# Expert layers of a two-MoE block: token rows loaded in 32-column pieces and turned by VectorE, six output banks, weight copies ahead of the sends

## The chip, the cores and the metric

One core of one Trainium2 chip runs the whole kernel in one launch. The metric is the device time of one execution in microseconds (us); of several runs the median is taken. The core's engines are TensorE (PE: matmuls, with PEld for its weight loads), VectorE (DVE), ScalarE (ACT), GpSimd (POOL) and SyncE (SP, which here only issues DMAs). Each runs its own instructions in order; between engines there are semaphores only.

## The reference

8192 tokens of 256 channels pass three layers: a mixture-of-experts layer, a recurrent mixing layer, and the same mixture-of-experts layer again with the same weights. The change touches the expert layers only. One of them computes

```
logits = layernorm(x) @ router_w.T + router_b        # 16 experts, the best 2 of each token
slot   = expert * 1280 + position among the tokens that chose the expert   # dropped from 1280 on
h      = gelu(packed[e] @ w1[e] + b1[e])             # packed: [16, 1280, 256], w1: [256, 1024]
y      = h @ w2[e] + b2[e]                           # w2: [1024, 256]
x      = x + 0.5 * sum over the 2 choices of gate * y
```

All of it is float32. To keep float32's accuracy the kernel splits each operand of the expert matmuls in a high part (rounded to the fast matmul type fp32r) and a low part (the rest), and adds three products.

## The kernel before

The program is a row of stages with a barrier between: `constants`, `route` (logits, slots; each token's row of 260 numbers, 256 channels and 4 of bookkeeping, is scattered to its slots in HBM), `experts` ("a", tiles ae_...), `mix_and_route`, `experts` ("b", tiles be_...), `finish`. The two `experts` stages are the same function.

**Tiling.** An expert's 1280 slots are five units (m = 0 to 4) of 256 slots, in three blocks of 512, 512 and 256. The 1024 hidden channels are eight chunks of 128. So an expert is 24 chunks, numbered 0 to 23: 0 to 7 for units 0 and 1, 8 to 15 for units 2 and 3, and 16 to 23, half as wide, for unit 4. The experts run in a hardware loop of two per turn (u = 0, 1); the first and the last turn are written out.

**Weights.** An expert's w1 and w2 come in four parts of 512 KB (k = 0, 1 of w1, 2 and 3 of w2) through two staging buffers. GpSimd rounds a part to its high half (`weights_high`, L685), VectorE subtracts to get the low half (`weights_low`, L736). While expert e is computed, e + 1's parts arrive. Part k + 2 may be loaded when part k's low half is made.

**TensorE** (`step`, L645): for chunk c first `up(c)` (L609, six matmuls into one of two PSUM banks pH), then `down(c - 2)` (L634 and L636, into four PSUM banks pO, one for 128 slots), and in chunks 2 and 4 of a block `turn` (L591): four 128x128 transposes of a unit's rows, into PSUM, for the block that follows.

**ScalarE** (L674): two GELU passes over pH per chunk, one in float32 (h) and one rounded (hT high). It may start chunk c when chunk c - 2 has been split.

**VectorE** goes through this order in each expert: `split_h(c)` (L764, hidden low half) in every chunk; ahead of it in chunks 1, 9 and 17 `out` (L779, L782: bias and the two halves of the product, from PSUM) of units 4 (of the expert before), 0 and 1, 2 and 3; behind it `split_x` (L747 to L758: high half, low half, gate and token numbers of a unit) of unit 2 in chunk 3, unit 3 in chunk 5, unit 4 in chunk 11, and of the next expert's units 0 and 1 in chunks 19 and 21; and `weights_low` of the next expert's parts 0 to 3 in chunks 4, 7, 12 and 15. The last operation of `split_x` frees the row buffer. Its gate operation (L753) overwrites what the send of the same unit of the expert before still reads, and waits for that (`stored`).

**GpSimd** in each expert: `send` (L692 gate factor, L700 two accumulating scatters to HBM) of the expert before's unit 4; the copies of parts 0 and 1 of the next expert; sends of units 0 and 1; copies of parts 2 and 3; sends of units 2 and 3.

**SP** in each expert, each line behind its own wait:

```
weights(part 0); bias; load(unit 2); load(unit 3)        # of the next expert; a load waits until
weights(part 1); weights(part 2); load(unit 4)           #   split_x of the same unit now in the buffer
weights(part 3); load(unit 0), load(unit 1) of the expert after the next   # is done (xp_free)
```

`load` (L544) is one DMA of 256 rows of 1040 bytes.

Of the kernel before, what the change touches and what calls it, by code (L numbers as in the profile page):

```python
# [6 lines left out]
U32 = mybir.dt.uint32  # L7
ALU = mybir.AluOpType
# [3 lines left out]
P = 128  # L12
# [429 lines left out]
def experts(nc, S, tag):  # L442

    with ExitStack() as ctx:
# [21 lines left out]
        b2 = [sb(f"b2_{u}", [P, D]) for u in range(2)]  # L466
        xp = [sb(f"xp{m}", [P, 2, ROW]) for m in range(UNITS)]
        xT = [[sb(f"xT{r}{k}", [P, DC, FULL], F32R) for k in "hl"] for r in range(2)]
# [4 lines left out]
        gate = [sb(f"gate{m}", [P, 2]) for m in range(UNITS)]  # L473
        pT = [ps(f"pT{r}", [P, DC, BS]) for r in range(2)]
        pH = [ps(f"pH{r}", [P, FULL]) for r in range(2)]
        pO = ps("pO", [P, 4, 2 * D])

# [21 lines left out]
        w2_d = S.w2.rearrange("e (c p) d -> e p c d", p=P)  # L499
        xp_d = S.slots[tag].rearrange("(n q p) d -> n p q d", p=P, q=2)  # L500

# [28 lines left out]
        with nc.Block() as block:  # L530
            @block.sync
            def _(sp):
# [7 lines left out]
                def load(i, u, m):  # L540
                    n = i * NU + (u * UNITS + m)
                    if due(n - UNITS + 1):
                        sp.wait_ge(xp_free, n - UNITS + 1)
                    sp.dma_start(xp[m][:, :, :], xp_d[n]).then_inc(xp_loaded[m], 16)  # L544

# [37 lines left out]
            def _(pe):  # L583
                def turn(i, u, m):
                    n = u * UNITS + m
                    pe.wait_ge(xp_loaded[m], i * 32 + (u * 16 + 16))
                    if due(i * NU + n - 1):
                        pe.wait_ge(xT_ready, i * NU + n - 1)
                    for q in range(2):
                        for k in range(DC):  # L590
                            t = pe.transpose(pT[n % 2][:, k, q * P:(q + 1) * P], xp[m][:, q, k * P:(k + 1) * P],  # L591
                                             S.ident[:, :])
                    t.then_inc(turned, 1)

                passes = [(HI, HI), (HI, LO), (LO, HI)]
# [19 lines left out]
                def emptied(u, b, j):  # L615

                    m = 2 * b + j
                    if b == 0:
                        return u * UNITS - 1 - j
                    return u * UNITS + m - 2  # L620

                def down(i, c):
# [7 lines left out]
                    for q in range(SIZES[b] // P):  # L630
                        if f == 0 and q % 2 == 0 and due(ii * NU + emptied(u, b, q // 2) + 1):
                            pe.wait_ge(out_ready, ii * NU + emptied(u, b, q // 2) + 1)
                        ts = slice(q * P, (q + 1) * P)
                        pe.matmul(pO[:, q, :], hT[s][HI][:, ts], w2[u][:, f, :, :].rearrange("p s d -> p (s d)"),  # L634
                                  start=(f == 0), stop=(f == FC - 1), skip_group_check=True)
                        t = pe.matmul(pO[:, q, 0:D], hT[s][LO][:, ts], w2[u][:, f, HI, :],  # L636
                                      start=False, stop=(f == FC - 1), skip_group_check=True)
# [4 lines left out]
                for m in units(0):  # L642
                    turn(0, 0, m)

                def step(i, first, last):  # L645
                    for c in range(NCH):
                        u, b, f = place(c)
                        up(i, c)
                        if not first or c >= LAG:
                            down(i, c - LAG)  # L650
                        u1, b1, over = after(u, b)
                        if f in (2, 4) and not (over and last):
                            j = f // 2 - 1
                            if j < len(units(b1)):
                                turn(i + 1 if over else i, u1, units(b1)[j])
# [25 lines left out]
            def _(pool):  # L681
# [25 lines left out]
                def step(i, first, last):  # L707
                    for u in range(2):
# [24 lines left out]
            def _(dve):  # L733
# [5 lines left out]
                def split_x(i, u, m):  # L739
                    n = u * UNITS + m  # L740
                    b = m // 2
                    r = (u * BLOCKS + b) % 2
                    ts = slice(m % 2 * BS, m % 2 * BS + BS)
                    dve.wait_ge(turned, i * NU + n + 1)
                    if m % 2 == 0 and due(i * NCH + (u * BLOCKS + b - 1) * FC):
                        dve.wait_ge(up_full, i * NCH + (u * BLOCKS + b - 1) * FC)
                    dve.tensor_copy(xT[r][HI][:, :, ts], pT[n % 2][:, :, :]).then_inc(xT_high, 1)  # L747
                    dve.wait_ge(xT_high, i * NU + n + 1)
                    dve.tensor_tensor(xT[r][LO][:, :, ts], pT[n % 2][:, :, :], xT[r][HI][:, :, ts],  # L749
                                      ALU.subtract).then_inc(xT_ready, 1)  # L750
                    if due(n + i * NU - UNITS + 1):
                        dve.wait_ge(stored[m], i * 64 + u * 32)
                    dve.scalar_tensor_tensor(out=gate[m][:, :], in0=xp[m][:, :, FIRST],  # L753
                                             scalar=S.iota_f[:, bass.ds(i * 2 + u, 1)], in1=xp[m][:, :, GATE01],
                                             op0=ALU.is_equal, op1=ALU.mult).then_inc(gate_part, 1)
                    dve.tensor_copy(to[m][:, :], xp[m][:, :, TOKEN].bitcast(U32))
                    dve.wait_ge(gate_part, i * NU + n + 1)
                    dve.tensor_tensor(gate[m][:, :], gate[m][:, :], xp[m][:, :, GATE1], ALU.add).then_inc(xp_free, 1)  # L758

# [7 lines left out]
                def out(i, u, m):  # L767
# [8 lines left out]
                    if m == 0:  # L776
                        dve.wait_ge(b2_loaded[u], i * 16 + 16)
                    banks = slice(2 * (m % 2), 2 * (m % 2) + 2)
                    dve.tensor_tensor(ob[m][:, :, :], pO[:, banks, D:2 * D],  # L779
                                      b2[u][:, :].unsqueeze(1).to_broadcast([P, 2, D]), ALU.add).then_inc(out_part, 1)  # L780
                    dve.wait_ge(out_part, n + 1)
                    dve.tensor_tensor(ob[m][:, :, :], pO[:, banks, 0:D], ob[m][:, :, :],  # L782
                                      ALU.add).then_inc(out_ready, 1)
# [1305 lines left out]
```

## Time and profile before

| | us |
|---|---|
| median of 3 runs (3336.36 to 3340.76) | 3338.8 |
| the profiled execution | 3340.38 |
| its span, first to last instruction | 3338.3 |
| TensorE busy | 2910.9 (87%) |
| VectorE busy | 1988.8 (60%) |
| GpSimd busy | 1700.8 (51%) |
| ScalarE busy | 1336.6 (40%) |

The profile is one execution. A line of it names engine, source line, operation, and tiles as out<-in (buffer numbers left out), with its count, shapes and times; an arrow in brackets says what ended the idle time before it. Matmuls are pipelined, so durations overlap and starts are the better measure. The first expert stage lies between 289 and 1283 us of the span, the second between 2305 and 3310.

### The profile page before, as it was taken

What the parts mean: (1) busy time and instruction counts of PE and PEld (TensorE: products, weight loads), DVE (VectorE), ACT (ScalarE), POOL (GpSimd) and SP (SyncE); (2) the same over time, 40 slices, a digit from 0 to 9 for tenths busy, and PEclk for the clock granted to TensorE, in tenths of its full rate; (3) what the DMA queues carried; (4) which work ended last, traced back from release to release, by engine and by line L of the source; (5) the groups of instructions that cost most, each with busy time, mean ns of one, the idle gap of its engine ahead of it and who ended that gap; (6) DMA issues with size and microseconds to landing.
All of it is one profiled execution on the core that took longest, in us unless ns stands there. A gap on an engine that the chain in (4) does not pass through costs nothing. (4 is left out here: it accounts for less than half of the span.)

```text
span 3338.3 us, 63192 instructions
## 1 busy us (share of the span) xinstructions
PE 2910.9 (87%) x22656; PEld 2346.5 (70%) x22656; DVE 1988.8 (60%) x4415; ACT 1336.6 (40%) x2281; POOL 1700.8 (51%) x1510
## 2 busy tenths in 40 slices
PE   4454999999999995899999999975999999999994
PEld 4443888888888883466666666664888888888883
DVE  4343555655655653578888888653565556555552
ACT  3341444444444441344444444321444444444442
POOL 2553454445444543356676677643454554554543
PEclk9999999999999997899999999866999999999997
DMA  9813343333333325501111111002333333343334
GB/s 308 281 68 99 75 86 82 74 88 80 78 81 74 82 48 157 162 15 40 34 46 35 45 37 43 33 31 91 89 75 88 74 79 80 74 85 77 77 63 117
DMA packets 232330, 279.72 MB, mean 84 GB/s; under 512 B 18839, under 2 KB 215771, under 8 KB 232000
## 3 DMA queue, kind: packets, MB, share of 16 engines
q1 hardware_dynamic: 173760, 203.16, 20.1%
q0 software_dynamic: 58368, 73.84, 13.0%
q8 instruction: 130, 2.13, 0.3%
q14 instruction: 72, 0.59, 0.1%
HBM read 141.13 MB, written 146.41 MB: 86 GB/s over the span
## 5 line engine op out<-in xcount | busy, mean ns | idle before, releaser
L674 ACT ACTIVATE be_h<-be_pH,b 128x512 f32<-128x512 f32 (+1 forms) x384 | 236.9, 617 | 540.7 <-PE be_pH L609 484.9
L674 ACT ACTIVATE ae_h<-ae_pH,b 128x512 f32<-128x512 f32 (+1 forms) x384 | 236.8, 617 | 539.1 <-PE ae_pH L609 485.6
L700 POOL DMA_INDIRECT acc_b<-be_ob,be_to x160 | 254.3, 1589 | 94.1 <-POOL be_ob L692 66.7
L700 POOL DMA_INDIRECT acc_a<-ae_ob,ae_to x160 | 254.1, 1588 | 94.1 <-POOL ae_ob L692 66.7
L692 POOL TENSOR_SCALAR ae_ob<-ae_ob,ae_gate 128x256 f32<-128x256 f32 x160 | 173.9, 1187 | 250.4 <-DVE ae_ob L782 250.4
L692 POOL TENSOR_SCALAR be_ob<-be_ob,be_gate 128x256 f32<-128x256 f32 x160 | 173.9, 1185 | 243.2 <-DVE be_ob L782 243.2
L1414 POOL TENSOR_TENSOR m_xf<-m_tmp,m_xT 128x512 f32<-128x512 f32 x160 | 181.2, 1158 | 121.7 <-DVE m_tmp L1135 121.4
L434 POOL DMA_INDIRECT slots_a<-ar_row,ar_sidx x128 | 125.9, 984 | 155.5 <-issue 146.9
L1467 POOL DMA_INDIRECT slots_b<-m_row,m_sidx x128 | 152.8, 1194 | 84.1 <-issue 84.1
L1709 PEld LDWEIGHTS m_PP<-m_RP,m_KS 64*64 64x64 f32 x6656 | 122.4, 140 | 84.8 <-issue 83.7
L1709 PE MATMUL m_PP<-m_RP,m_KS 64*64 64x64 f32 x6656 | 137.3, 227 | 34.3 <-DVE m_A L1165 33.2
L764 DVE TENSOR_TENSOR ae_hT3l<-ae_h,ae_hT3h 128x512 fp32r<-128x512 f32 (+1 forms) x96 | 58.2, 606 | 162.4 <-ACT ae_hT3h L674 161.2
L764 DVE TENSOR_TENSOR be_hT3l<-be_h,be_hT3h 128x512 fp32r<-128x512 f32 (+1 forms) x96 | 58.2, 606 | 161.6 <-ACT be_hT3h L674 159.7
L1135 DVE SCALAR_TENSOR_TENSOR m_tmp<-m_B,m_ch,m_xx 128x512 f32<-128x512 f32 x160 | 112.0, 741 | 47.8 <-PE m_B L1799 40.2
L1178 DVE TENSOR_TENSOR m_RP<-m_RP,m_tot 128x512 f32<-128x512 f32 x96 | 82.1, 855 | 96.1 <-PE m_PP L1709 96.1
L634 PE MATMUL be_pO<-be_w,be_hT1h 128*128 128x512 f32 x320 | 118.7, 402 | 16.0 <-DVE be_hT1l L764 15.8
L634 PE MATMUL ae_pO<-ae_w,ae_hT1h 128*128 128x512 f32 x320 | 118.5, 401 | 16.0 <-DVE ae_hT1l L764 15.9
L634 PE MATMUL be_pO<-be_w,be_hT0h 128*128 128x512 f32 x320 | 121.9, 409 | 8.6 <-DVE be_ob L782 7.5
L634 PE MATMUL ae_pO<-ae_w,ae_hT0h 128*128 128x512 f32 x320 | 121.8, 409 | 7.8 <-DVE ae_ob L782 6.7
L634 PE MATMUL ae_pO<-ae_w,ae_hT3h 128*128 128x512 f32 x320 | 117.0, 396 | 0.1
L634 PE MATMUL be_pO<-be_w,be_hT3h 128*128 128x512 f32 x320 | 116.9, 396 | 0.1
L634 PE MATMUL be_pO<-be_w,be_hT2h 128*128 128x512 f32 x320 | 117.0, 396 | 0.0
(339 smaller groups left out, 9382.9 us busy)
## 6 DMA issues: line engine op xcount, KB each, us to landing
ae_stage<-in_w SPq DMA_DIRECT2D x64, 512.0 KB
be_stage<-in_w SPq DMA_DIRECT2D x64, 512.0 KB
slots_a<-empty SPq DMA_DIRECT2D x10, 2080.0 KB, 19.4
ae_xp<-slots_a SPq DMA_DIRECT2D x80, 260.0 KB
slots_b<-empty SPq DMA_DIRECT2D x10, 2080.0 KB, 19.0
be_xp<-slots_b SPq DMA_DIRECT2D x80, 260.0 KB
ar_xin<-in_x SPq DMA_DIRECT2D x16, 512.0 KB, 6.0
acc_a<-ar_xin SPq DMA_DIRECT2D x16, 512.0 KB
```

The lines of the kernel that those rows point to most:

```text
L434: pool.indirect_dma_start(S.slots[tag][:, :], bass.IndirectOffsetOnAxis(ap=sidx[u][:, q, k:k + 1], axis=0), row[u][:, q, :], None, bounds_ ...
L634: pe.matmul(pO[:, q, :], hT[s][HI][:, ts], w2[u][:, f, :, :].rearrange("p s d -> p (s d)"), start=(f == 0), stop=(f == FC - 1), skip_group ...
L674: t = act.activation(dst[:, 0:SIZES[b]], pH[c % 2][:, 0:SIZES[b]], ACT.Gelu, bias=S.b1[:, bass.ds(i * (2 * FC) + (u * FC + f), 1)])
L692: t = pool.tensor_scalar(ob[m][:, q, :], ob[m][:, q, :], gate[m][:, q:q + 1], None, ALU.mult)
L700: pool.indirect_dma_start(S.acc[tag][:, :], bass.IndirectOffsetOnAxis(ap=to[m][:, q:q + 1], axis=0), ob[m][:, q, :], None, bounds_check=T ...
L764: dve.tensor_tensor(hT[s][LO][:, 0:SIZES[b]], h32[c % 2][:, 0:SIZES[b]], hT[s][HI][:, 0:SIZES[b]], ALU.subtract).then_inc(h_split, 1)
L1135: drains(dve.scalar_tensor_tensor(out=tmp[m % TMP][:, :], in0=bank(f"M{m}", g)[:, :], scalar=ch[:, 1 + f, k:k + 1], in1=xx[:, k, :], op0=A ...
L1178: dve.tensor_tensor(rp[:, :, 1, :], rp[:, :, 1, :], pieces(l)[:, :, 0:1].to_broadcast([P, DC * GT >> (l + 1), 1 << l]), ALU.mult).then_inc ...
L1414: pool.tensor_tensor(xf[f][:, k, :], tmp[m % TMP][:, :], xT[g % 2][:, k, 1:GT + 1], ALU.add).then_inc(mixed, 1)
L1467: pool.indirect_dma_start(S.slots["b"][:, :], bass.IndirectOffsetOnAxis(ap=sidx[w][:, q, k:k + 1], axis=0), row[w][:, q, :], None, bounds_ ...
L1709: t = pe.matmul(PP[c * N:c * N + N, h, to], ks[rows, r, ts], rp[rows, r, ss], start=True, stop=True, skip_group_check=True)
```

## The change

- A unit's rows come in eight DMAs, each for 32 partitions and one of two channel halves: partition i takes, of eight rows 32 apart, 32 channels (128 bytes) each. A ninth DMA brings the four bookkeeping columns (`tail`). The unit's semaphore then counts nine DMAs.
- VectorE turns the unit with one instruction in blocks of 32x32, SBUF to SBUF (`x32`), in `split_x`, and takes high and low half from there. TensorE's `turn` and its two PSUM banks are gone.
- The two banks go to the outputs: three pairs `pO[0..2]`, units 0 to 4 in pairs 0, 1, 2, 0, 1. `down` waits for the unit that had the pair before.
- GpSimd copies all four weight parts before it sends units 0 to 3.

```diff
-        xp = [sb(f"xp{m}", [P, 2, ROW]) for m in range(UNITS)]
+        xq = [sb(f"xq{m}", [P, DC, BS]) for m in range(UNITS)]
+        tail = [sb(f"tail{m}", [P, 2, ROW - D]) for m in range(UNITS)]
+        x32 = [sb(f"x32_{r}", [P, DC, BS]) for r in range(2)]
...
-        pT = [ps(f"pT{r}", [P, DC, BS]) for r in range(2)]
         pH = [ps(f"pH{r}", [P, FULL]) for r in range(2)]
-        pO = ps("pO", [P, 4, 2 * D])
+        pO = [ps(f"pO{r}", [P, 2, 2 * D]) for r in range(3)]
+        HOME = (0, 1, 2, 0, 1)
...
+        xq_d = S.slots[tag].rearrange("(n b i) d -> n i b d", b=BS // BLK, i=BLK)
+        ARRIVED = 16 * (DC * P // BLK + 1)
...
-                    sp.dma_start(xp[m][:, :, :], xp_d[n]).then_inc(xp_loaded[m], 16)
+                    for j in range(P // BLK):
+                        for k in range(DC):
+                            cs = slice(k * P + j * BLK, k * P + j * BLK + BLK)
+                            sp.dma_start(xq[m][j * BLK:(j + 1) * BLK, k, :].rearrange("i (b d) -> i b d", d=BLK),
+                                         xq_d[n][:, :, cs]).then_inc(xp_loaded[m], 16)
+                    sp.dma_start(tail[m][:, :, :], tail_d[n][:, :, D:ROW]).then_inc(xp_loaded[m], 16)
...
-                        u1, b1, over = after(u, b)
-                        if f in (2, 4) and not (over and last):
-                            j = f // 2 - 1
-                            if j < len(units(b1)):
-                                turn(i + 1 if over else i, u1, units(b1)[j])
...
-                            for k in range(2):
+                            for k in range(4):
                                 weights_high(i1, u1, k)
                         for m in units(0):
                             send(i, u, m)
-                        if more:
-                            for k in range(2, 4):
-                                weights_high(i1, u1, k)
                         for m in units(1):
                             send(i, u, m)
...
+                    dve.wait_ge(xp_loaded[m], i * 2 * ARRIVED + (u + 1) * ARRIVED)
+                    if due(i * NU + n - 1):
+                        dve.wait_ge(xT_ready, i * NU + n - 1)
+                    dve.transpose(x32[n % 2][:, :, :].rearrange("p c t -> p (c t)"),
+                                  xq[m][:, :, :].rearrange("p c t -> p (c t)")).then_inc(turned, 1)
                     dve.wait_ge(turned, i * NU + n + 1)
...
-                    dve.tensor_copy(xT[r][HI][:, :, ts], pT[n % 2][:, :, :]).then_inc(xT_high, 1)
+                    dve.tensor_copy(xT[r][HI][:, :, ts], x32[n % 2][:, :, :]).then_inc(xT_high, 1)
```

## Rows read from the trace of the kernel before

**Rows 1.** Stage table of the long stretch of stage one: PE, PEld, DVE, ACT, POOL busy.

```profile
361.00:1277.00 916.00, 892.55 (x4867) 755.96 (x4866) 530.24 (x938) 405.37 (x722) 445.31 (x358) 1.00 0.36 76
```

**Rows 2.** Timeline at the ends of the first expert stage: start us, us, engine, line.

```profile
289.07 0.82 SPq L538 DMA_DIRECT2D ae_stage<-in_w  x2
...
299.96 0.79 PE L609 MATMUL ae_pH<-ae_xT0h,ae_w_0h 128*128 128x512 f32 x1 [3.31 <-DVE ae_xT0l L749]
...
1276.31 0.69 DVE L779 TENSOR_TENSOR ae_ob<-ae_pO,ae_b 128x512 f32<-128x512 f32 x1 [1.10 <-PE ae_pO L636]
```

**Rows 3.** Waits of TensorE in that stretch: us in total, times, longest us.

```profile
PE ae_pO L634 <- DVE ae_hT1l L764: 14.8, 14, 1.6
PE ae_pO L634 <- DVE ae_ob L782: 6.5, 30, 0.3
```

**Rows 4.** Timeline of TensorE around the turn of one unit.

```profile
612.86 0.60 PE L591 MATMUL ae_pT<-ident,ae_xp 128*128 128x128 f32 x4
613.22 0.48 PE L609 MATMUL ae_pH<-ae_xT1h,ae_w_1h 128*128 128x512 f32 x1
```

**Rows 5.** Waits of VectorE in the long stretch of stage one.

```profile
DVE ae_w L736 <- POOL ae_w L685: 64.9, 14, 5.2
```

**Rows 6.** Timeline of VectorE, chunks 5 to 15 of one expert (chunk 5 at 622.38).

```profile
622.38 0.69 DVE L764 TENSOR_TENSOR ae_hT1l<-ae_h,ae_hT1h 128x512 fp32r<-128x512 f32 x1 [1.40 <-ACT ae_hT1h L674]
622.99 0.68 DVE L747 CAST ae_xT0h<-ae_pT 128x512 fp32r<-128x512 f32 x1
623.71 0.69 DVE L749 TENSOR_TENSOR ae_xT0l<-ae_pT,ae_xT0h 128x512 fp32r<-128x512 f32 x1
...
624.57 0.16 DVE L758 TENSOR_TENSOR ae_gate<-ae_gate,ae_xp 128x2 f32<-128x2 f32 x1
...
630.12 1.23 DVE L736 TENSOR_TENSOR ae_w_0l<-ae_stage,ae_w_0h 128x1024 fp32r<-128x1024 f32 x1 [1.44 <-POOL ae_w_0h L685]
...
632.83 0.69 DVE L779 TENSOR_TENSOR ae_ob<-ae_pO,ae_b 128x512 f32<-128x512 f32 x1 [0.87 <-PE ae_pO L636]
...
635.48 0.89 DVE L764 TENSOR_TENSOR ae_hT1l<-ae_h,ae_hT1h 128x512 fp32r<-128x512 f32 x1
...
640.48 0.68 DVE L747 CAST ae_xT1h<-ae_pT 128x512 fp32r<-128x512 f32 x1
...
642.09 0.42 DVE L758 TENSOR_TENSOR ae_gate<-ae_gate,ae_xp 128x2 f32<-128x2 f32 x1
...
649.87 0.68 DVE L764 TENSOR_TENSOR ae_hT1l<-ae_h,ae_hT1h 128x512 fp32r<-128x512 f32 x1
...
652.05 0.69 DVE L764 TENSOR_TENSOR ae_hT3l<-ae_h,ae_hT3h 128x512 fp32r<-128x512 f32 x1 [0.90 <-ACT ae_hT3h L674]
```

**Rows 7.** Timeline of SP's queue: six 32-column strips loaded in the middle stage.

```profile
1294.90 3.19 SPq L1058 DMA_DIRECT2D m_maa_w<-in_maa_w  x6
```

**Rows 8.** Timeline of SP's queue in the same expert.

```profile
625.47 0.89 SPq L538 DMA_DIRECT2D ae_stage<-in_w  x2
642.69 0.37 SPq L544 DMA_DIRECT2D ae_xp<-slots_a  x1
643.17 0.41 SPq L538 DMA_DIRECT2D ae_stage<-in_w  x1
```

**Rows 9.** DMA view of 1299.4 to 1300.0, when the strips pass.

```profile
DMA packets 1044, 0.13 MB, mean 210 GB/s; under 512 B 1044, under 2 KB 1044, under 8 KB 1044
```

**Rows 10.** Timeline of GpSimd (POOL) in the same expert.

```profile
617.26 1.62 POOL L685 CAST ae_w_0h<-ae_stage 128x1024 fp32r<-128x1024 f32 x1
629.05 1.04 POOL L685 CAST ae_w_0h<-ae_stage 128x1024 fp32r<-128x1024 f32 x1 [10.17 <-DMA ae_stage<-in_w]
634.45 1.82 POOL L692 TENSOR_SCALAR ae_ob<-ae_ob,ae_gate 128x256 f32<-128x256 f32 x2 [4.36 <-DVE ae_ob L782]
...
640.07 2.41 POOL L692 TENSOR_SCALAR ae_ob<-ae_ob,ae_gate 128x256 f32<-128x256 f32 x2
...
646.26 2.60 POOL L685 CAST ae_w<-ae_stage 128x1024 fp32r<-128x1024 f32 x2
```

More of the change, by code:

```diff
@@ L499, in experts @@
         w2_d = S.w2.rearrange("e (c p) d -> e p c d", p=P)
-        xp_d = S.slots[tag].rearrange("(n q p) d -> n p q d", p=P, q=2)
+        tail_d = S.slots[tag].rearrange("(n q p) d -> n p q d", p=P, q=2)
+        BLK = 32
+        xq_d = S.slots[tag].rearrange("(n b i) d -> n i b d", b=BS // BLK, i=BLK)
+        ARRIVED = 16 * (DC * P // BLK + 1)
         def part(i, u, k):
@@ L583, in _ @@
             def _(pe):
[L584 to L593, printed above, removed]
                 passes = [(HI, HI), (HI, LO), (LO, HI)]
@@ L617, in emptied @@
                     m = 2 * b + j
-                    if b == 0:
-                        return u * UNITS - 1 - j
-                    return u * UNITS + m - 2
+                    before = [k for k in range(m) if HOME[k] == HOME[m]]
+                    if before:
+                        return u * UNITS + before[-1]
+                    return (u - 1) * UNITS + [k for k in range(UNITS) if HOME[k] == HOME[m]][-1]
                 def down(i, c):
@@ L633, in down @@
                         ts = slice(q * P, (q + 1) * P)
-                        pe.matmul(pO[:, q, :], hT[s][HI][:, ts], w2[u][:, f, :, :].rearrange("p s d -> p (s d)"),
+                        to = pO[HOME[2 * b + q // 2]]
+                        pe.matmul(to[:, q % 2, :], hT[s][HI][:, ts], w2[u][:, f, :, :].rearrange("p s d -> p (s d)"),
                                   start=(f == 0), stop=(f == FC - 1), skip_group_check=True)
-                        t = pe.matmul(pO[:, q, 0:D], hT[s][LO][:, ts], w2[u][:, f, HI, :],
+                        t = pe.matmul(to[:, q % 2, 0:D], hT[s][LO][:, ts], w2[u][:, f, HI, :],
                                       start=False, stop=(f == FC - 1), skip_group_check=True)
@@ L640, in down @@
                     t.then_inc(chunk_down, 1)
-                for m in units(0):
-                    turn(0, 0, m)
                 def step(i, first, last):
@@ L746, in split_x @@
                         dve.wait_ge(up_full, i * NCH + (u * BLOCKS + b - 1) * FC)
-                    dve.tensor_copy(xT[r][HI][:, :, ts], pT[n % 2][:, :, :]).then_inc(xT_high, 1)
+                    dve.tensor_copy(xT[r][HI][:, :, ts], x32[n % 2][:, :, :]).then_inc(xT_high, 1)
                     dve.wait_ge(xT_high, i * NU + n + 1)
-                    dve.tensor_tensor(xT[r][LO][:, :, ts], pT[n % 2][:, :, :], xT[r][HI][:, :, ts],
+                    dve.tensor_tensor(xT[r][LO][:, :, ts], x32[n % 2][:, :, :], xT[r][HI][:, :, ts],
                                       ALU.subtract).then_inc(xT_ready, 1)
@@ L752, in split_x @@
                         dve.wait_ge(stored[m], i * 64 + u * 32)
-                    dve.scalar_tensor_tensor(out=gate[m][:, :], in0=xp[m][:, :, FIRST],
-                                             scalar=S.iota_f[:, bass.ds(i * 2 + u, 1)], in1=xp[m][:, :, GATE01],
+                    dve.scalar_tensor_tensor(out=gate[m][:, :], in0=tail[m][:, :, FIRST - D],
+                                             scalar=S.iota_f[:, bass.ds(i * 2 + u, 1)], in1=tail[m][:, :, GATE01 - D],
                                              op0=ALU.is_equal, op1=ALU.mult).then_inc(gate_part, 1)
-                    dve.tensor_copy(to[m][:, :], xp[m][:, :, TOKEN].bitcast(U32))
+                    dve.tensor_copy(to[m][:, :], tail[m][:, :, TOKEN - D].bitcast(U32))
                     dve.wait_ge(gate_part, i * NU + n + 1)
-                    dve.tensor_tensor(gate[m][:, :], gate[m][:, :], xp[m][:, :, GATE1], ALU.add).then_inc(xp_free, 1)
+                    dve.tensor_tensor(gate[m][:, :], gate[m][:, :], tail[m][:, :, GATE1 - D], ALU.add).then_inc(xp_free, 1)
                 def split_h(i, c):
@@ L777, in out @@
                         dve.wait_ge(b2_loaded[u], i * 16 + 16)
-                    banks = slice(2 * (m % 2), 2 * (m % 2) + 2)
-                    dve.tensor_tensor(ob[m][:, :, :], pO[:, banks, D:2 * D],
+                    dve.tensor_tensor(ob[m][:, :, :], pO[HOME[m]][:, :, D:2 * D],
                                       b2[u][:, :].unsqueeze(1).to_broadcast([P, 2, D]), ALU.add).then_inc(out_part, 1)
                     dve.wait_ge(out_part, n + 1)
-                    dve.tensor_tensor(ob[m][:, :, :], pO[:, banks, 0:D], ob[m][:, :, :],
+                    dve.tensor_tensor(ob[m][:, :, :], pO[HOME[m]][:, :, 0:D], ob[m][:, :, :],
                                       ALU.add).then_inc(out_ready, 1)
```

## The prediction

> **What bounds the kernel now.** I read the stage table first: in the long stretch of the first expert stage TensorE is busy 892.55 of 916 us, and DMA engines and VectorE have room (36% and 530 us) [rows 1]. The second expert stage runs the same code. From its first matmul (299.96) to the last output sum (1276.31) the stage takes 976.35 us, 61.0 per expert [rows 2]. TensorE's list of waits then says what it lacks: 14.8 us for split hidden rows and 6.5 us for emptied banks, 1.4 per expert [rows 3]. In TensorE's timeline a turn of one unit holds it 0.36 us (612.86 to 613.22) [rows 4], 1.8 per expert for five units. So TensorE alone, with no turn and no wait, would need 61.0 - 1.8 - 1.4 = 57.8 us per expert. That is the floor the change can reach; the question is what else takes longer than 57.8 once it is made.
>
> **What leaves TensorE.** The turns: 5 x 0.36 per expert, 58 us in 32 experts. The waits: the fourteen of 14.8 us come where VectorE stands in chunk 12 for a weight copy that GpSimd makes only after two sends (VectorE's 64.9 us, 14 times [rows 5]); with the copies first they go. The bank waits (6.5 us) go too, but in chunk 17 VectorE's two output sums still stand ahead of the split that TensorE needs next, so part comes back there. Together at most 3.2 per expert, if nothing new is late.
>
> **What VectorE gets.** Per unit one 128x512 turn and a wait on itself. No such turn is in the trace. The nearest rows are the cast of the same shape, which with the wait on itself takes 0.72 start to start (622.99 to 623.71), and the split, 0.61 (622.38 to 622.99) [rows 6]. I take 0.72, with 0.61 and twice the cast (1.44) as ends. The Trainium skill (VectorE: DVE Perf Modes, The three transpose paths) gives 311 ns for 128x128 in bf16; four of these are an estimate of 1.24, which no row here shows, and by it the period below would be 1.0 longer. The cast from SBUF in place of PSUM I leave at 0.72; the lower end is half of it. VectorE's busy time (530 of 916) has room for all this; only its order matters, since every operation behind a wait stands still.
>
> **What SP and the DMA engines get.** Each unit is issued as nine DMAs in place of one, eight of 256 pieces of 128 bytes and one for the four last columns. Both halves of the price are in this trace, because the middle stage loads a weight matrix in six strips of just this shape. SP takes 3.19 us for the six, 0.53 each [rows 7]; single issues of the row loads are 0.37 long and 0.48 apart (642.69 to 643.17) [rows 8]. The DMA engines pass 1044 such packets in 0.6 us [rows 9], 256 in 0.15 us. So the bytes are cheap (nine DMAs: 1.3 us) and the issue is dear: 8 x 0.53 = 4.24 us more for each unit, on a queue where weights stand behind rows. Ends: 0.37 and 0.60 each. The Trainium skill (DMA: Bandwidth & Descriptors, Issuing engines are not separate DMA queues) says that the time to initiate a DMA is usually small relative to the DMA itself; here the rows have it the other way round, 0.53 against 0.15, and by the rule the eight would add only 1.2.
>
> **Who waits for that.** SP issues weight part 1 right behind the loads of units 2 and 3, and part 3 right behind unit 4. Unit 3's load may go when VectorE has split the unit before it in that buffer (chunk 5), unit 4's after chunk 11. GpSimd now makes all four copies before it sends anything, so its five sends start only when part 3 has come; and the next expert's first copy stands behind the fifth send. VectorE waits for that first copy in chunk 4, ahead of chunk 5. This closes a ring once per expert. Its pieces, in us:
> - five sends, one by one: 5.62 (634.45 to 640.07) and 6.19 (to 646.26), mean 5.9 [rows 10]: 29.5
> - copy of part 0: 1.62 (617.26) [rows 10]; VectorE's low half, 1.23 [rows 6]: 2.85
> - split of chunk 5, 0.61, then unit 3: now 1.74 (622.99 to 624.73), plus the turn 0.72 [rows 6]: 3.07
> - from unit 3 free to part 1 landed: now 624.73 to 629.05, 4.32 [rows 6, 10], plus 4.24: 8.56
> - copy of part 1 and low half: 629.05 to 630.12, plus 1.23 [rows 6, 10]: 2.30
> - split 8, two output sums (632.83 to 635.48), split 9 [rows 6]: 0.61 + 2.65 + 0.61 = 3.87
> - both GELU passes of chunk 11, which stand behind split 9: as in 650.55 to 652.05 [rows 6]: 1.50
> - split 11, 0.61, then unit 4: 2.03 (640.48 to 642.51) plus 0.72 [rows 6]: 3.36
> - unit 4 free to part 3 landed: 642.51 to 643.17 [rows 6, 8], plus 4.24, plus a landing of 3.58 (625.47 to 629.05) [rows 8, 10]: 8.48
> - copy of part 3, as 629.05's: 1.04
>
> The sum is 64.5 us, above 57.8 and above today's 61.0. So TensorE's relief is hidden: it stands some 6 us per expert, mostly where chunk 8's down matmuls wait for the split behind the low half of part 1. The ring of today has no such length, since the sends of units 0 and 1 go out before parts 2 and 3 are copied.
>
> **Sum for the time.** Start of a stage: SP issues 68 DMAs before the second expert's part 0 (2 weights, 18 row pieces, 2, 27, 1 bias, 18), 68 x 0.53 = 36.0 from 289.07 [rows 2, 7], 325.1; it lands at 328.7. The ring without its sends (35.0) brings the first part 3 to 363.7. Fourteen more rings end at 363.7 + 14 x 64.5 = 1266.7. Behind the last copy come eight half chunks (4 of 20 full ones, 11.6) and the last expert, which waits for no weights (57.8): 1336.1, against 1276.3 now. That is +59.8 in each of two stages, +120 on the profiled execution's 3340.4: 3460. The median of the runs is 1.6 below it: **3458 us**. One us more or less in the ring is worth 28 us.
>
> The ends of the ring: issue spacing 0.37 to 0.60 (sixteen extra issues: -2.6, +1.1), sends 5.62 or 6.19 (-1.4, +1.5), turns (-0.2, +1.4), casts from SBUF (-0.7), copies at 1.62 each while VectorE is busy (+1.2). Not all fall on one side; half of either sum gives 62.1 to 67.1, 3390 to 3531.
>
> **Rivals.**
> 1. *The ring does not close, the kernel gets faster.* If the eight extra issues cost their data only (8 x 0.15 = 1.2 in place of 4.24), the ring is 64.5 - 2 x 3.04 = 58.4, just over TensorE's 57.8. Fifteen experts gain 2.6 and the last one 3.2, 42 per stage: 3340 - 84 - 2 = 3254. The point from which it decides is an issue spacing of 0.31 (64.5 - 16 x 0.22 = 61.0). This is what the skill's rule named above would make of the time. For it: SP is idle most of an expert. Against it: no issue of rows or strips was under 0.37. Between spacings of 0.15 and 0.31 it gives 3254 to about 3325. Chance 0.18.
> 2. *GpSimd slower than now.* Turns and casts now read SBUF on VectorE while GpSimd sends and copies. With every send at 6.19 and the copies of parts 1 and 3 at 1.62, the ring is 64.5 + 1.45 + 1.16 = 67.1: +73, 3531. For it: today's copies take 1.62 when they overlap other work and 1.04 when not [rows 10]. Against: half of the sends already show 5.62 beside a busy VectorE. Chance 0.14.
> 3. *The ring comes out at today's period.* Spacing 0.40 and sends of 5.7 make 64.5 - 2.1 - 1.0 = 61.4; with the slower start and the faster last expert the time is within a few us of 3339. Chance 0.06.
> 4. *The copies do not come first in effect* (a copy put earlier in GpSimd's program that stands waiting for its part is no earlier). This is half of the forecast itself: parts 0 to 2 are earlier, part 3 is not, and all sends stand behind it.
>
> **How the numbers follow.** Forecast 0.62, rivals 1 to 3 0.18, 0.14 and 0.06. The forecast's own range is 3390 to 3531. I give 3290 to 3530: it leaves out half of rival 1 (0.09) and half of rival 2 (0.07). About 0.2% (7 us) is what a measurement of this kernel can tell from no change. Faster 0.18, same 0.06, slower 0.76.
>
> **What would show it.** In the profile of the changed kernel: SP's row loads in runs of nine, 0.5 apart; the weight issue behind unit 3 some 4 us later after its unit is free; GpSimd standing for the staged part 3 while output sums are ready, then five sends without a gap and the first copy right behind; VectorE waiting for the copies of parts 0 and 1 (now short) and no longer for part 2; TensorE idle in front of the down matmuls of chunk 8; 64 to 65 us between equal points of two experts; perhaps a gate operation of unit 1 waiting for its own store, which now comes late. The forecast is wrong if issues come under 0.4 apart, if part 3 lands before unit 0's output is ready, or if TensorE still has no wait over 2 us.

## The result, and the profile after

The changed kernel takes 3638.7 us (median of 8 runs, 3633.2 to 3640.8) against 3340.0 of the kernel before: 1.0892 times as long, 95% interval 1.088 to 1.0904. The direction was forecast, the size was not: +119 us were forecast, +299 came, and 3639 lies above the range's 3530. First the busy times from the head of the page, then the stage table from the first part 3 on (us; PE, PEld, DVE, ACT, POOL busy; clock; DMA share; GB/s).

```profile
PE 2948.1 (81%) x22016; PEld 2352.4 (65%) x22016; DVE 2068.7 (57%) x4575; ACT 1337.8 (37%) x2281; POOL 1783.4 (49%) x1510
```

```profile
366.00:1400.00 1034.00, 900.82 (x4475) 750.15 (x4474) 557.17 (x1004) 396.95 (x708) 484.24 (x358) 0.93 0.40 68
```

TensorE was busy for 97% of the long stretch [rows 1] and is now for 87% of it. The granted clock is 0.93 where it was 1.00. In that stretch these are TensorE's two longest waits, and VectorE's for GpSimd and for a store (us, times, longest):

```profile
PE ae_pO L635 <- DVE ae_hT0l L759: 78.1, 29, 6.2
PE ae_pO L635 <- DVE ae_hT2l L759: 44.0, 15, 3.6
```

```profile
DVE ae_w_0l L726 <- POOL ae_w_0h L678: 77.2, 13, 9.2
DVE ae_gate L748 <- DMA acc_a<-ae_ob,ae_to: 71.5, 30, 4.7
DVE ae_w_1l L726 <- POOL ae_w_1h L678: 68.9, 12, 8.6
DVE ae_w L726 <- POOL ae_w L678: 13.1, 12, 1.8
```

The waits of before [rows 3, 5] are gone or small: VectorE's for parts 2 and 3 fell from 64.9 to 13.1 us. In their place stand the waits for parts 0 and 1 (77.2 and 68.9 us in even and odd experts, 12.6 and 13.3 before), and TensorE's for the split of chunk 8 (hT0l) behind them. TensorE's second row (hT2l) is the split of chunk 22, which on VectorE stands behind a gate operation that waits for its own store; in TensorE's timeline:

```profile
667.17 0.50 PE L635 MATMUL ae_pO<-ae_w,ae_hT2h 128*128 128x512 f32 x1 [2.80 <-DVE ae_hT2l L759]
```

One ring of the prediction, in GpSimd's, SP's and VectorE's timelines (start, us, engine, line, and in brackets the idle time before and what ended it):

```profile
649.70 2.90 POOL L685 TENSOR_SCALAR ae_ob<-ae_ob,ae_gate 128x256 f32<-128x256 f32 x2
...
656.42 3.07 POOL L685 TENSOR_SCALAR ae_ob<-ae_ob,ae_gate 128x256 f32<-128x256 f32 x2
...
663.30 2.39 POOL L685 TENSOR_SCALAR ae_ob<-ae_ob,ae_gate 128x256 f32<-128x256 f32 x2
...
669.47 2.41 POOL L685 TENSOR_SCALAR ae_ob<-ae_ob,ae_gate 128x256 f32<-128x256 f32 x2
...
675.68 2.39 POOL L685 TENSOR_SCALAR ae_ob<-ae_ob,ae_gate 128x256 f32<-128x256 f32 x2
...
681.05 1.56 POOL L693 DMA_INDIRECT acc_a<-ae_ob,ae_to  x1 [0.30 <-issue]
682.05 1.61 POOL L678 CAST ae_w_0h<-ae_stage 128x1024 fp32r<-128x1024 f32 x1
696.20 1.04 POOL L678 CAST ae_w_0h<-ae_stage 128x1024 fp32r<-128x1024 f32 x1 [12.54 <-DMA ae_stage<-in_w]
697.62 1.78 POOL L678 CAST ae_w<-ae_stage 128x1024 fp32r<-128x1024 f32 x1 [0.38 <-DMA ae_stage<-in_w]
718.33 1.04 POOL L678 CAST ae_w<-ae_stage 128x1024 fp32r<-128x1024 f32 x1 [18.92 <-DMA ae_stage<-in_w]
719.35 3.32 POOL L685 TENSOR_SCALAR ae_ob<-ae_ob,ae_gate 128x256 f32<-128x256 f32 x2
```

```profile
687.85 3.85 SPq L552 DMA_DIRECT2D ae_xq<-slots_a  x8
...
692.56 0.92 SPq L543 DMA_DIRECT2D ae_stage<-in_w  x2
710.00 3.82 SPq L552 DMA_DIRECT2D ae_xq<-slots_a  x8
...
714.50 0.41 SPq L543 DMA_DIRECT2D ae_stage<-in_w  x1
```

```profile
656.42 0.70 DVE L737 STREAM_TRANSPOSE ae_x<-ae_xq 128x512 f32<-128x512 f32 x1
657.15 0.70 DVE L742 CAST ae_xT1h<-ae_x 128x512 fp32r<-128x512 f32 x1
...
684.84 0.68 DVE L759 TENSOR_TENSOR ae_hT1l<-ae_h,ae_hT1h 128x512 fp32r<-128x512 f32 x1
685.44 0.70 DVE L737 STREAM_TRANSPOSE ae_x<-ae_xq 128x512 f32<-128x512 f32 x1
686.18 0.43 DVE L742 CAST ae_xT0h<-ae_x 128x512 fp32r<-128x512 f32 x1
...
687.51 0.16 DVE L753 TENSOR_TENSOR ae_gate<-ae_gate,ae_tail 128x2 f32<-128x2 f32 x1
...
697.28 1.23 DVE L726 TENSOR_TENSOR ae_w_0l<-ae_stage,ae_w_0h 128x1024 fp32r<-128x1024 f32 x1 [7.90 <-POOL ae_w_0h L678]
698.42 1.52 DVE L759 TENSOR_TENSOR ae_hT0l<-ae_h,ae_hT0h 128x512 fp32r<-128x512 f32 x1
...
703.11 0.68 DVE L759 TENSOR_TENSOR ae_hT2l<-ae_h,ae_hT2h 128x512 fp32r<-128x512 f32 x1
706.99 0.69 DVE L759 TENSOR_TENSOR ae_hT3l<-ae_h,ae_hT3h 128x512 fp32r<-128x512 f32 x1 [3.19 <-ACT ae_hT3h L667]
...
709.66 0.16 DVE L753 TENSOR_TENSOR ae_gate<-ae_gate,ae_tail 128x2 f32<-128x2 f32 x1
```

Read it in order of time. Five sends run without a gap from 649.70 to 682.05, and the copy of part 0 stands right behind them. Unit 3 is free at 687.67. SP then issues nine DMAs before part 1, which GpSimd takes at 696.20; VectorE, which waits for that copy, stands 7.90 us. After chunk 11's split (706.99) unit 4 is free at 709.82, nine DMAs follow, part 3 comes at 718.33, and the next five sends start at 719.35. Over fourteen experts of each stage the ring is 70.5 us long, by the ends of the copies of part 3; before, the same points were 61.0 apart.

### The profile page after: what moved, and what is told of

It reads as the page before. It is cut to its first block and busy times, and to the rows that moved or that the text cites. A ratio compares the mean times of both kernels' runs of the same rounds, so it can differ in the third digit from the quotient of the medians.

```text
span 3639.6 us, 65258 instructions
## 1 busy us (share of the span) xinstructions
PE 2948.1 (81%) x22016; PEld 2352.4 (65%) x22016; DVE 2068.7 (57%) x4575; ACT 1337.8 (37%) x2281; POOL 1783.4 (49%) x1510
## 5 line engine op out<-in xcount | busy, mean ns | idle before, releaser
L1408 POOL TENSOR_TENSOR m_xf<-m_tmp,m_xT 128x512 f32<-128x512 f32 x160 | 181.3, 1160 | 118.5 <-DVE m_tmp L1129 118.3
L685 POOL TENSOR_SCALAR be_ob<-be_ob,be_gate 128x256 f32<-128x256 f32 x160 | 214.4, 1580 | 20.2 <-DVE be_ob L776 20.2
L685 POOL TENSOR_SCALAR ae_ob<-ae_ob,ae_gate 128x256 f32<-128x256 f32 x160 | 212.6, 1587 | 20.2 <-DVE ae_ob L776 20.2
L635 PE MATMUL ae_pO<-ae_w,ae_hT0h 128*128 128x512 f32 x320 | 136.5, 451 | 81.6 <-DVE ae_hT0l L759 81.4
L635 PE MATMUL be_pO<-be_w,be_hT0h 128*128 128x512 f32 x320 | 135.8, 449 | 81.7 <-DVE be_hT0l L759 81.3
L678 POOL CAST ae_w<-ae_stage 128x1024 fp32r<-128x1024 f32 x32 | 47.6, 1488 | 297.0 <-DMA ae_stage<-in_w 297.0
L678 POOL CAST be_w<-be_stage 128x1024 fp32r<-128x1024 f32 x32 | 47.9, 1496 | 291.4 <-DMA be_stage<-in_w 291.4
L635 PE MATMUL ae_pO<-ae_w,ae_hT2h 128*128 128x512 f32 x320 | 122.4, 412 | 44.0 <-DVE ae_hT2l L759 44.0
L1172 DVE TENSOR_TENSOR m_RP<-m_RP,m_tot 128x512 f32<-128x512 f32 x96 | 95.8, 998 | 82.3 <-PE m_PP L1703 82.2
L635 PEld LDWEIGHTS ae_pO<-ae_w,ae_hT0h 128*128 128x128 f32 x320 | 67.4, 211 | 106.8 <-issue 60.2
```

Of the source, the lines that this page charges most:

```text
L635: pe.matmul(to[:, q % 2, :], hT[s][HI][:, ts], w2[u][:, f, :, :].rearrange("p s d -> p (s d)"), start=(f == 0), stop=(f == FC - 1), skip_g ...
L685: t = pool.tensor_scalar(ob[m][:, q, :], ob[m][:, q, :], gate[m][:, q:q + 1], None, ALU.mult)
L1408: pool.tensor_tensor(xf[f][:, k, :], tmp[m % TMP][:, :], xT[g % 2][:, k, 1:GT + 1], ALU.add).then_inc(mixed, 1)
```

## The experiments

The first question was which part of the change closes the ring, the second why it is 70.5 us long and not 64.5. The third was what the kernel takes with the ring open. Each group of runs stands beside its own runs of the kernel before (medians 3334 to 3344), so that the ratios compare best.

**Copies of parts 2 and 3 back behind the sends of units 0 and 1.**

```diff
-                            for k in range(4):
+                            for k in range(2):
                                 weights_high(i1, u1, k)
                         for m in units(0):
                             send(i, u, m)
+                        if more:
+                            for k in range(2, 4):
+                                weights_high(i1, u1, k)
```

> The changed kernel, with one thing undone: parts 2 and 3 are copied behind the sends of units 0 and 1 again, as before. Theory A (the ring of the prediction, with the sends inside it): two of the five sends, 2 x 6.4 = 12.8 us, leave the ring, which falls from the measured 70.5 to 57.7 us, no longer than what TensorE needs (57.8). Expected are 58 to 60 us per expert and a time of 3250 to 3330. Theory B (nine issues and VectorE's turn cost TensorE the time wherever the copies stand): the period stays near 70 and the time over 3580. Theory C (both in part, because weight parts 2 and 3, now late, are waited for by VectorE in chunks 12 and 15): 62 to 66 us per expert, 3380 to 3500.

Measured: 3468.3 us, ratio 1.0396 (1.0379 to 1.0414), 64.6 and 65.0 us per expert in the two stages. Theory C has the size, and half of its reason. TensorE's waits in the twelve and a half experts from 440 to 1250 us:

```profile
PE ae_pO L635 <- DVE ae_hT0l L762: 38.2, 13, 3.4
PE ae_pO L635 <- DVE ae_hT1l L762: 24.2, 22, 2.9
```

The second row is mostly chunk 13's split, behind VectorE's wait for part 2 in chunk 12, as Theory C has it. The first, and larger, is chunk 8's, behind VectorE's wait of some 7 us in chunk 7 for part 1, which still stands behind unit 3's nine issues. So the issues cost twice: a wait inside each expert, with no ring (2.9 us of TensorE), and the ring above it. The prediction saw only the ring. The two rows are 5.0 of the some 7 us per expert above 57.8; the granted clock of that stretch is 0.97, which makes the rest at least in part.

**Weights ahead of the rows on SP.**

```diff
                             weights(i1, u1, 0)
+                            weights(i1, u1, 1)
                             bias(i1, u1)
-                            for m in units(1):
-                                load(i1, u1, m)
-                            weights(i1, u1, 1)
+                            load(i1, u1, 2)
                             weights(i1, u1, 2)
-                            for m in units(2):
-                                load(i1, u1, m)
+                            load(i1, u1, 3)
                             weights(i1, u1, 3)
+                            load(i1, u1, 4)
```

> The changed kernel with all its parts, and another order on SP alone: weight parts 0 and 1 go first, part 2 behind unit 2's rows, part 3 behind unit 3's, unit 4's rows last. Number of DMAs and copies stay. Theory A (it is the rows in front of the weights that close the ring): the two stretches from a free row buffer to a landed weight part (8.5 us each) leave the chain from first copy to last, the ring falls to about 50 us, and TensorE's 57.8 us rule with small waits: 58 to 59.5 us per expert, 3240 to 3310 in all, faster than the kernel before. Theory B (the 32 more issues per expert or the 32 more packets of each DMA queue slow the weights themselves wherever they stand): over 64 us per expert, over 3450. Theory C (the five sends one behind the other, now 32.4 us, hold the first copy so late that VectorE waits in chunk 4 all the same): 60 to 63 us per expert, 3330 to 3420.

Measured: 3258.3 us, ratio 0.9766 (0.975 to 0.9782), 57.6 and 57.9 us per expert, faster than both kernels. Theory A holds: the number of DMAs is that of the changed kernel (40 more per expert than before, not the 32 of the expectation), and only their order on the queue closed the ring. TensorE's stage row and its longest wait in that run:

```profile
361.00:1230.00 869.00, 855.04 (x4596) 728.33 (x4596) 583.22 (x1022) 407.77 (x727) 479.99 (x361) 1.00 0.47 81
```

```profile
PE ae_pO L634 <- DVE ae_hT1l L758: 8.3, 16, 0.5
```

TensorE is busy for 98% at a granted clock of 1.00, and the period is close to the 57.8 that the prediction had worked out as the floor.

**The kernel before with all copies ahead of the sends**, the same edit of `range(2)` to `range(4)` in the old kernel.

> The kernel before with one part of the change alone: all four weight copies ahead of the sends of units 0 to 3; rows still come in one DMA per unit and TensorE turns them. Theory A (the ring closes only with the issues): the same ring is 29.5 + 2.85 + 2.35 + 4.32 + 2.30 + 3.87 + 1.50 + 2.64 + 4.24 + 1.04 = 54.6 us here, under the 61.0 of an expert, so nothing gets longer; the fourteen waits of VectorE for part 2 (64.9 us) go and TensorE gains up to 1.4 us per expert: 3295 to 3342. Theory B (copies ahead of the sends cost by themselves, since output buffers and stores come late): 64 us per expert or more, over 3430.

Measured: 3309.3 us, ratio 0.9925 (0.9901 to 0.9948), 60.1 us per expert. Theory A: the order that closes the ring in the changed kernel is a gain where a unit is one DMA.

**Filler for TensorE in its stand.**

```diff
+                        if c % CH == FC + LAG and not (last and u == 1):
+                            pe.wait_ge(gelu_done, i * NCH + c)
+                            for _ in range(18):
+                                pe.matmul(pH[(c + 1) % 2][:, 0:FULL], w1[u][HI][:, 0, 0:P],
+                                          xT[(u * BLOCKS + b) % 2][HI][:, 0, 0:FULL], start=True, stop=True)
                         if not first or c >= LAG:
                             down(i, c - LAG)
```

What it is to test is in TensorE's timeline and two stretches of the changed kernel (columns as in the stage table):

```profile
700.08 0.79 PE L635 MATMUL ae_pO<-ae_w,ae_hT0h 128*128 128x512 f32 x1 [4.50 <-DVE ae_hT0l L759]
...
702.80 0.63 PE L608 MATMUL ae_pH<-ae_xT0h,ae_w_1h 128*128 128x512 f32 x1
703.22 0.63 PE L608 MATMUL ae_pH<-ae_xT0l,ae_w_1h 128*128 128x512 f32 x1
```

```profile
700.00:703.00 3.00, 2.92 (x9) 2.52 (x10) 2.93 (x5) 1.27 (x2) 0.00 (x0) 0.50 0.00 0
...
706.00:710.00 4.00, 4.00 (x22) 3.42 (x22) 2.76 (x7) 2.22 (x4) 0.00 (x0) 1.00 0.00 0
```

After 4.50 us in which it did nothing, TensorE ran at a granted clock of 0.50 (1.2 of 2.4 GHz) until about 706. Chunk 11's up matmuls (from 702.80) started 0.42 apart there; chunk 12's, from 707.03 and at a clock of 1.00 again, 0.23 apart.

> The changed kernel, and in front of the down matmuls of chunk 8 eighteen matmuls of 128x512 whose result nobody reads (18 x 0.22 = 4 us), in the place where TensorE stands 4.5 us per expert. Theory A (the stand lowers the granted clock from 1.00 to 0.50, so that the matmuls of chunk 11 run at 0.43 us each in place of 0.23 and the GELU passes that the ring waits for come 2.3 us later): the clock stays at 1.00 in those microseconds, the ring is 2.3 us shorter, 28 rings: about 64 us less, 3560 to 3600. Theory B (those microseconds are not on the ring, or the wait of chunk 11 has another cause): 3630 to 3650. If the filler delays the down matmuls by itself, the time rises above 3650.

Measured: 3587.1 us, ratio 1.0758 (1.074 to 1.0776) against 1.0892, by the ratios 45 us less; the period is 68.6 us. The same places in this run:

```profile
680.01 4.37 PE L650 MATMUL ae_pH<-ae_xT0h,ae_w_1h 128*128 128x512 f32 x18
```

```profile
684.00:687.00 3.00, 2.64 (x13) 1.73 (x12) 2.93 (x6) 1.27 (x2) 0.00 (x0) 1.00 0.00 0
687.00:690.00 3.00, 3.00 (x16) 2.52 (x15) 1.68 (x3) 1.27 (x2) 0.00 (x0) 1.00 0.00 0
```

The clock stays at 1.00, and the ring is 1.9 us shorter with 4.4 us of useless work in it. Theory A, with 1.9 in place of 2.3.

**Seventeen DMAs for a unit, with the same packets.**

```diff
-                            sp.dma_start(xq[m][j * BLK:(j + 1) * BLK, k, :].rearrange("i (b d) -> i b d", d=BLK),
-                                         xq_d[n][:, :, cs]).then_inc(xp_loaded[m], 16)
+                            for g in range(2):
+                                sp.dma_start(xq[m][j * BLK:(j + 1) * BLK, k, g * P:(g + 1) * P]
+                                             .rearrange("i (b d) -> i b d", d=BLK),
+                                             xq_d[n][:, g * 4:(g + 1) * 4, cs]).then_inc(xp_loaded[m], 16)
```

> The changed kernel with each of the eight row pieces split in two, so that a unit comes in seventeen DMAs in place of nine; the packets stay the same in number and size (128 bytes). Theory A (the number of issues on SP sets the two stretches of 8.5 us from a free row buffer to a landed weight part): eight issues more at 0.49 us are 3.9 us more in each, 7.8 per ring, 28 rings, and 32 issues more at the start of each of two stages (31 us): 3640 + 218 + 31 = about 3890; 3820 to 3960, since a longer stand may lower TensorE's clock for longer. Theory B (the small packets fill the DMA queues, and the issues only look long because they are held back by them): the same packets, so at most 30 us more, 3640 to 3670.

Measured: 3947.2 us, ratio 1.1807 (1.1788 to 1.1827), 79.4 and 79.0 us per expert. Sixteen pieces of half the packets take SP as long per issue as eight did (8.20 us, 0.51 each, against 0.48), and TensorE's stand grows from 4.50 to 9.89 us (SP's and TensorE's timelines):

```profile
675.81 8.20 SPq L553 DMA_DIRECT2D ae_xq<-slots_a  x16
```

```profile
692.58 0.79 PE L637 MATMUL ae_pO<-ae_w,ae_hT0h 128*128 128x512 f32 x1 [9.89 <-DVE ae_hT0l L761]
```

Theory A: with the packets unchanged, the ring grew by 8.7 us for 16 more issues in it. The time is 57 us above the 3890 worked out, for two reasons. The start of a stage has seven units in front of the second expert's weights where I had counted four, and the first ring has its two stretches too: the first part 3 came 31.8 us later in the first stage (397.9 against 366.1), where half of 31 had been counted, some 32 us in two stages. And the 28 rings grew by 8.7 in place of 7.8, some 25.

**Weights first, copies of parts 2 and 3 back** (both diffs above).

> The changed kernel with weights ahead of rows on SP (3258 us), and parts 2 and 3 copied behind the sends of units 0 and 1 again. Theory A (once the weights come early, the copies ahead of the sends still earn what VectorE waited for part 2 in chunk 12, and what that cost TensorE, some 0.8 to 1.5 us per expert): 3280 to 3310. Theory B (the place of the copies makes no difference then): 3250 to 3268. Theory C (the sends early are worth more): under 3250.

Measured: 3366.0 us, ratio 1.0065 (1.0044 to 1.0085). No theory had this size. VectorE waits 5.2 us per expert for part 2 (total, times, longest), where it waited 4.6 in the kernel before [rows 5]:

```profile
DVE ae_w L728 <- POOL ae_w L677: 62.0, 12, 6.2
```

TensorE's wait behind it, in the same stretch of 440 to 1160 us:

```profile
PE ae_pO L634 <- DVE ae_hT1l L761: 29.9, 23, 3.4
```

The period is 60.9 and 61.2. In the old kernel that wait cost TensorE 1.1 us per expert [rows 3], and its removal earned 0.9 (61.0 to 60.1); here it is worth 3.3 (61.1 less 57.8). The trace accounts for most of it. TensorE stands 2.5 us per expert in that row, where the same row of the version of 3258 us is 0.5 (6.2 us in that stretch), and the granted clock is 0.98 where it was 1.00, by an estimate 1.2 of 61 us. Why the stand is longer than in the old kernel is not shown; that TensorE, without its turns, comes to the same point earlier would explain it.

**The kernel before with both orders**, copies ahead of the sends and weights ahead of the rows.

> The kernel before with the two orders alone, copies ahead of the sends on GpSimd and weights ahead of rows on SP; rows in one DMA per unit, turned by TensorE, four output banks. Theory A (what is left of the gain of the version of 3258 us is TensorE's relief of five turns of 0.36 us per expert): 1.8 x 32 = 58 us less a few for waits that come back, so 3295 to 3315, no faster than with the copies alone (3309). Theory B (the order of SP's queue earns the whole gain, and the turn on VectorE nothing): 3250 to 3268.

Measured: 3299.1 us, ratio 0.9865 (0.9849 to 0.9882), 59.6 us per expert. Theory A: the two orders earn 1.35%, and the turn on VectorE with its two banks another 1% (0.9766 against 0.9865). One clause of it missed: by the ratios this is somewhat faster than the copies alone (0.9925).

**Output sums behind the split, in chunks 1, 9 and 17**, on top of the version of 3258 us.

```diff
                         if f == 1 and not (first and c < FC):
                             u0, b0, _ = place(c - FC)
+                            split_h(i, c)
                             for m in units(b0):
                                 out(i if c >= FC else i - 1, u0, m)
-                        split_h(i, c)
+                        else:
+                            split_h(i, c)
```

> The version of 3258 us, and on VectorE the two output sums of chunks 1, 9 and 17 behind that chunk's split in place of ahead of it. Theory A (TensorE's waits for the split of chunk 17, 17.3 us in 14 experts, come from the two output sums ahead of it, and the six banks leave time for these): 1.2 us per expert less, 3215 to 3230. Theory B (the bank of unit 0 or 1 is then freed too late for unit 3 or 4, or the sends start late and hold the first copy): 3258 or more.

Measured: 3281.3 us, ratio 0.9811 (0.9794 to 0.9827). Theory B. The wait for the split left TensorE's list, and one for banks came, 0.8 us each time. (The 17.3 us of the expectation is one wait counted in two lists, TensorE's matmuls and its weight loads, 7.2 and 10.1 us from 440 to 1250; the matmuls' list has 0.5 per expert to gain, not 1.2.)

```profile
PE ae_pO L634 <- DVE ae_ob L775: 9.4, 12, 0.8
```

**Only chunk 17's sums behind the split** (`if b == 2` ahead of the moved call), **and beside it the same kernel with another start**, where the rows of the second expert's units 0 and 1 go out behind its weight parts 0 and 1.

> The version of 3258 us, and on VectorE only chunk 17's two output sums (units 2 and 3) behind the split; chunks 1 and 9 stay as they were. The version with all of them behind the split took 3281, with new waits of TensorE for banks, two per expert. Theory A (these waits are those of unit 3 for the pair of unit 0, and of the next unit 1 for the pair of unit 4, the two pairs without a spare; the pairs of units 2 and 3 are wanted again only in the next expert): no bank wait over 0.3 us on average, the wait for the split of chunk 17 gone, 3215 to 3240. Theory B (the sends of units 2 and 3 start late and hold the first copy, or the split is not what TensorE waits for): 3258 or more.

> The kernel beside it (output sums of chunk 17 behind the split), and at the start of a stage the second expert's weight parts 0 and 1 ahead of its first ten microseconds of row issues (two units of nine DMAs). Theory A (TensorE's one wait of 8.3 us in the first expert ends 18 issues at 0.5 us earlier): 8 us less per stage, 14 to 18 less than the kernel beside it. Theory B (the wait then hangs on the rows of units 3 and 4, or on the second expert's rows): within 5 us of it.

Measured: 3250.3 us, ratio 0.9723 (0.971 to 0.9737), and 3234.8 us, ratio 0.968 (0.9667 to 0.9694). The first is right in kind, with neither the wait for the split nor one for banks left in TensorE's list, and less than hoped: 14 us by the ratios (0.9766 to 0.9723), not 18 to 43. That is near the 16 that 0.5 us in 32 experts make. The second is as expected: TensorE's wait in the first expert was 8.28 us in the version of 3258 us and is 1.67 in the last one (a row of each). The last version's experts take 57.0 and 57.7 us in the two stages, so 57.8 was a little more than TensorE's floor.

```profile
329.50 0.79 PE L634 MATMUL ae_pO<-ae_w,ae_hT1h 128*128 128x512 f32 x1 [8.28 <-DVE ae_hT1l L758]
```

```profile
326.10 0.50 PE L635 MATMUL ae_pO<-ae_w,ae_hT1h 128*128 128x512 f32 x1 [1.67 <-DVE ae_hT1l L759]
```

The four orders together, as ratios to the kernel before:

| rows, SP's order | copies behind two sends | copies ahead |
|---|---|---|
| one DMA, rows first | 1 | 0.9925 |
| nine DMAs, rows first | 1.0396 | 1.0892 (the change) |
| nine DMAs, weights first | 1.0065 | 0.9766 |
| one DMA, weights first | not tried | 0.9865 |

## Why the prediction was right in direction and wrong in size

**Right: what closes the ring.** The first part 3 was copied by 366.1 in a stage that began 1.7 us later (290.7), so 364.4 against the 363.7 forecast. That is in part luck: the 68 issues took 34.8 us for 36.0, the landing and the ring without its sends 2.0 more than forecast. The stretches from a free unit to a landed part, in which the eight extra issues lie, came out within 0.03. The Trainium skill (DMA: Bandwidth & Descriptors, Issuing engines are not separate DMA queues) holds the time to initiate a DMA for usually small relative to the DMA. This trace has eight issues of 32 KB in 3.85 us, and the run with seventeen DMAs shows that it is the issues that cost. Rival 1 falls with that. Its price, 3254, is the price of a kernel that TensorE bounds; the run with the ring opened in another way takes nearly that (3258), with the issues as dear as before.

**Wrong: three terms of the sum.** What failed is the length of the ring: the sends, the stretch to chunk 11's split and the split of chunk 8 were priced too low. The ring shown above, from one first send to the next, against the prediction's pieces:

| piece | forecast | measured |
|---|---|---|
| five sends | 29.5 | 32.35 |
| copy 0, low half | 2.85 | 2.79 |
| split 5, unit 3 | 3.07 | 2.83 |
| unit 3 free to part 1 | 8.56 | 8.53 |
| copy 1, low half | 2.30 | 2.22 |
| split 8, two sums, split 9 | 3.87 | 4.69 |
| to the split of chunk 11 | 1.50 | 3.88 |
| split 11, unit 4 | 3.36 | 2.83 |
| unit 4 free to part 3 | 8.48 | 8.51 |
| copy 3 | 1.04 | 1.02 |
| sum | 64.5 | 69.65 |

- *"five sends, one by one: 5.62 ... and 6.19 ..., mean 5.9"*. The 5.62 was a send that followed a wait, the 6.19 one that followed another send [rows 10]. In the ring all of them follow other work: three took 6.17, 6.21 and 6.37, and the first two 6.72 and 6.88. Their scaling took 2.90 and 3.07 where the others' took 2.39 to 2.41. The first falls beside VectorE's low half of part 3 and output sums, the second beside its turn, cast and low half of a unit (656.42, 657.15). Over the 28 rings of the trace the second's scaling averages 2.93, and the third's, with VectorE idle, 2.41; that the neighbour is the cause is argued, not tested. The mean was taken over two different things, where only one of them occurs. The same holds for the copies: 1.62 and 1.04 were not "overlap other work" and not. The record of a copy behind a send starts before the scatter's ends: the scatter of 681.05 ends at 682.61, and the copy, "1.61" long, at 683.66, 1.05 later.
- *"both GELU passes of chunk 11, which stand behind split 9 ... 1.50"*. The path was wrong, and the price was read where TensorE ran at full clock. The passes waited for chunk 11's up matmuls, which stand behind chunk 8's down matmuls on TensorE and so behind the stand that the prediction itself forecast. Both groups ran at a clock of 0.50, and the split of chunk 11 begins 2.4 us later than forecast (ScalarE's timeline):

```profile
705.69 0.69 ACT L667 ACTIVATE ae_h<-ae_pH,b 128x512 f32<-128x512 f32 x1 [4.27 <-PE ae_pH L608]
```

In the filler run, at a clock of 1.00, the same piece took 2.00 in place of 3.88 (VectorE's timeline there, splits of chunks 10 and 11). So the clock is worth 1.9 us of a ring, and 0.5 is left for the path. Both were consequences of the forecast that the sum left out.

```profile
687.49 0.68 DVE L764 TENSOR_TENSOR ae_hT2l<-ae_h,ae_hT2h 128x512 fp32r<-128x512 f32 x1
689.49 0.69 DVE L764 TENSOR_TENSOR ae_hT3l<-ae_h,ae_hT3h 128x512 fp32r<-128x512 f32 x1 [1.32 <-ACT ae_hT3h L672]
```

- *"split 8, two output sums ..., split 9"*: split 8 took 1.52 in place of 0.61, beside GpSimd's copy of part 2, which now comes right behind part 1's, since both are issued together (692.56) and no send stands between. That the copy is the cause is argued, not tested.

The other seven pieces together are 0.9 below their forecast. The mean over both stages is 70.5, and its 6.0 us above the forecast, 28 times, are 168 of the 181 us that the median is off; the rest lies at the ends of the stages. The range failed with them: its ends were those of single operations, and none of them held a cost of the wait itself.

**Rival 2** had the sends at 6.19 and a ring of 67.1 (3531). It was right that the sends were too cheap, and its reason, turns and casts that read SBUF on VectorE, fits the second of the five and not the last three. It had neither the clock nor the split of chunk 8.

**Right:** GpSimd's wait for the staged part 3, VectorE's new waits for parts 0 and 1, TensorE's for chunk 8, and the gate operation that waits for its own late store (71.5 us, 30 times), which the prediction gave as a perhaps. That wait lies beside the sends and not on the ring; through the split of chunk 22 it makes TensorE stand another 2.9 us per expert (44.0 us, 15 times), which the ring hides.

**Missed:** that the issues hold part 1 back inside each expert as well, ring or none; the run with the copies put back shows what that costs. Fewer DMAs for a unit were not tried.

## What to carry to other kernels

A queue that only issues has a length of its own: count the issues that stand ahead of each transfer that somebody waits for, and put the few long-awaited ones first; the same 45 row issues per expert stand in a kernel 9% slower than before and in one 2% faster, by their place. Price an operation in the state in which the new schedule will find it (behind a wait or back to back, beside which neighbour), and where a forecast makes TensorE stand, price also the slower clock behind the stand. Whether an order is good depends on the queue beside it: the copies ahead of the sends were worth -0.75%, +5% and -3% with three different orders and sizes of SP's issues.

## What the runs showed of the hardware

- The turn of 128x512 float32 in 32x32 blocks took 0.70 us, near the 0.72 taken. The estimate of 1.24 from the bf16 figure of the Trainium skill (VectorE: DVE Perf Modes, The three transpose paths) is not borne out for this float32 turn.
- The cast of 128x512 from SBUF took 0.43 us where it took 0.68 from PSUM [rows 6]; the prediction had counted no gain. Beside GpSimd it can be longer. In VectorE's and GpSimd's timelines of the run with the copies put back, a cast of 2.38 us ends 0.30 after GpSimd's copy does:

```profile
645.68 2.38 DVE L745 CAST ae_xT0h<-ae_x 128x512 fp32r<-128x512 f32 x1
```

```profile
646.15 1.61 POOL L678 CAST ae_w_0h<-ae_stage 128x1024 fp32r<-128x1024 f32 x1
```

The Trainium skill (SBUF — State Buffer, Terms) says that VectorE and GpSimd arbitrate for a shared port pair that one of them holds for a whole instruction. A blocked cast fits these rows, but it begins 0.47 ahead of the copy's record, while a scatter of GpSimd still runs (645.14, 1.56 us long), so they do not show what held it; no run here was made to test it.
- While SP issued a unit's nine DMAs, their packets kept the DMA engines 38% busy (DMA view, 687.5 to 692.5: packets, MB, share), so the issuing queue, not the packets, set the pace, as the run with seventeen DMAs also shows:

```profile
q1 hardware_dynamic: 1984, 0.24, 37.7%
```
